# Small matrices and W_disp loaded through ScalarE's queue and converted there, displacement projected in two steps without a merged matrix

**Trace summary.** One profiled execution on the slowest core, in us unless ns is written; L12 is line 12 of the kernel. 1 busy time (PEld: TensorE's weight loads), 2 busy tenths in 40 slices (PEclk: granted clock), 3 DMA queues, 4 the chain that ended last, 5 costly groups with the idle time before them and its releaser, 6 DMA issues.

```text
span 825.4 us, 12727 instructions; the slowest of 8 cores (809.1 to 825.4 us)
## 1 busy us (share of the span) xinstructions
PE 523.3 (63%) x4105; PEld 262.6 (32%) x4105; DVE 630.6 (76%) x835; ACT 660.2 (80%) x699; POOL 138.2 (17%) x129
## 2 busy tenths in 40 slices
PE   0746426264785851574497758671587778896986
PEld 0422213021333320131143523330254353452653
DVE  4484533997979588878898988869998899775561
ACT  0497974999899999998879999989999999640321
POOL 3152020021010101220002024101200222111022
PEclk9978867565887975686689879875789899898999
DMA  9759883076220011976102029584304543739111
GB/s 186 120 93 172 203 154 88 0 150 132 64 52 1 26 52 19 175 144 133 41 14 64 27 58 211 106 151 102 65 23 69 115 114 62 155 57 179 43 52 51
DMA packets 148948, 76.84 MB, mean 93 GB/s; under 512 B 131523, under 2 KB 132947, under 8 KB 148628
## 3 DMA queue, kind: packets, MB, share of 16 engines
q1 hardware_dynamic: 141508, 64.59, 35.9%
q0 software_dynamic: 7376, 11.44, 9.2%
HBM read 44.33 MB, written 19.01 MB: 77 GB/s over the span
## 4 chain that ended last, share of the span: by engine, by line
ACT 25%; PE 23%; DVE 19%; issue 14%; DMA 14%; SPq 3%; POOL 1%; DVEq 1%; ACTq 0%; POOLq 0%
ACT s_ring L921 14%; DVE s_ring L724 9%; ACT s_ring L915 7%; PE ps_q L1126 4%; PE ps_q L1145 4%; DMA s_wb<-Ebuf 4%; PE ps_x L1076 3%; PE ps_q L1032 3%; PE ps_q L1157 3%; DMA s_bd<-BD 2%; DMA Ebuf<-s_w 2%; PE ps_q L1170 2%; DMA s_lnfm<-s_tokT 2%; DVE s_xk L808 2%; SPq L624 2%
## 5 line engine op out<-in xcount | busy, mean ns | idle before, releaser
L724 DVE TENSOR_TENSOR s_ring<-s_D 128x2048 bf16<-128x2048 bf16 x256 | 320.4, 1278 | 31.5 <-PE ps_x L1076 29.6
L921 ACT ACTIVATE s_ring<-s_ring,s_pcols 128x512 bf16<-128x512 bf16 (+1 forms) x384 | 297.4, 857 | 2.8 <-DVE s_ring L724 2.7
L915 ACT ACTIVATE s_ring<-s_ring,s_bdmgc 128x2048 bf16<-128x2048 bf16 x128 | 247.9, 1994 | 17.1 <-DVE s_ring L724 17.0
L1076 PE MATMUL ps_x<-s_ring,s_bd 128*32 128x256 bf16 (+1 forms) x1536 | 98.7, 371 | 191.7 <-ACT s_ring L921 98.8
L1076 PEld LDWEIGHTS ps_x<-s_ring,s_bd 128*32 128x32 bf16 x1536 | 35.4, 103 | 246.2 <-issue 244.3
L553 POOL TENSOR_TENSOR s_rs<-s_ve,s_mhalf 128x1 f32<-128x1 f32 (+2 forms) x34 | 37.5, 1102 | 448.5 <-DVE s_ve L680 448.5
L1126 PE MATMUL ps_q<-s_wcp,s_stage 128*128 128x512 bf16 x256 | 76.0, 455 | 15.9 <-DVE s_stage L782 15.9
L1145 PE MATMUL ps_q<-s_xk,s_wk 128*128 128x256 bf16 x512 | 70.9, 303 | 9.3 <-DVE s_xk L808 9.3
L1032 PE MATMUL ps_q<-s_wval,s_lnfm 128*128 128x512 bf16 x224 | 65.1, 448 | 12.9 <-DMA s_lnfm<-s_tokT 12.9
L541 POOL TENSOR_TENSOR s_x<-s_th,s_x 128x512 f32<-128x512 f32 x32 | 45.1, 1411 | 140.8 <-DVE s_th L826 140.7
L1170 PE MATMUL ps_q<-s_wv,s_kact 128*128 128x512 bf16 x256 | 65.7, 407 | 4.0 <-ACT s_kact L954 4.0
(11 more groups left out here) (104 smaller groups left out, 603.6 us busy)
## 6 DMA issues: line engine op xcount, KB each, us to landing
s_x<-xs SPq DMA_DIRECT2D x19, 512.0 KB, 5.7
out<-s_x SPq DMA_DIRECT2D x16, 512.0 KB, 3.2
s_xt<-xs SPq DMA_DIRECT2D x13, 512.0 KB, 4.9
VALbuf<-s_stage SPq DMA_DIRECT2D x16, 256.0 KB, 4.0
s_v<-VALbuf SPq DMA_DIRECT2D x16, 256.0 KB, 4.7
Ebuf<-s_w SPq DMA_DIRECT2D x16, 256.0 KB, 4.0
s_wval<-W_val POOLq DMA_DIRECT2D x8, 256.0 KB, 8.7
s_wcp<-W_cproj POOLq DMA_DIRECT2D x8, 256.0 KB, 7.3
```

Of the source, the lines that this page charges most:

```text
L724: e.tensor_tensor(AP(s_ring[:, :].tensor, ring(G), [[NR * 2048, 128], [2 * w, n], [w, 2], [1, w]]), AP(d, 2 * pi * DW + 1 + j0, [[row, 128 ...
L915: e.activation(out=at, in_=at, func=AF.Gelu, bias=s_bdmgc[:, 0:1]).then_inc(a_act, 1)
L921: k = e.activation(out=at, in_=at, func=AF.Gelu, bias=s_pcols[:, j:j + 1])
L1076: i = e.matmul(ps_x[32 * cg:32 * cg + 32, w * ht:w * ht + w], s_bd32[:, pi * 128 + v * 32:pi * 128 + v * 32 + 32], s_ring[:, at + ht * w:a ...
```

**Timings so far.**

| | before |
|---|---|
| time, median of 3 (lowest to highest) | 825.61 us (822.59 to 834.8) |
| profiled execution: time, span of its slowest core | 826.89 us, 825.4 us |
| spans of the 8 cores | 809.1 to 825.4 us |
| busy PE / DVE / ACT / POOL | 523.3 / 630.6 / 660.2 / 138.2 us |
| granted TensorE clock, mean of a core | 0.808 to 0.815 |
| GELU on ScalarE (L921 and L915) | 297.4 + 247.9 us |
| subtract on VectorE (L724) | 320.4 us |

**Computes.**

```python
disp = (x @ W_disp).reshape(B, T, nh, bd)             # x is layernormed; 1024 -> 16 heads of 16
val = (x @ W_val).reshape(B, T, nh, hs)               # 16 heads of 64
strain = disp_win - disp[:, :, :, None, :]            # window of 64 tokens
bond_act = gelu(strain @ W_strain + rel_emb @ W_pos)
damage_act = gelu(strain @ W_dmg + b_dmg)
logits = bond_act @ W_bond - 10 * sigmoid(damage_act @ W_dmg_out + b_dmg_out)
out = softmax(masked logits) applied to val_win, then @ W_cproj
x = x + out
xr, xk = mixes of layernorm(x) with the token before
x = x + sigmoid(xr @ W_r) * (square(relu(xk @ W_k)) @ W_v)
```

**Modification.** IDENT, W_disp, BDSD and BD32 are no longer converted by GpSimd's queue: ScalarE's queue loads them as f32, and ScalarE converts them to bf16. The merged matrix and the steps that built it are gone. The displacement is projected with W_disp alone ("disp"), copied to SBUF ("dispev", "disp0ev"), and multiplied by BDSD in a second step ("dsd", now one matmul per output instead of 16). Two x tiles of SyncE's queue move behind the small constants, and `plan` has other landing times.

```diff
-LANDING = {"trd": 4.5, "yrd": 4.5, "ldx": 5.0, "vst": 3.0, "dump": 3.5, "read": 3.0, "ldv": 3.3, "ldx1": 3.0, "ldx2": 4.5, "out": 3.0}
+LANDING = {"trd": 2.5, "yrd": 2.5, "ldx": 5.0, "vst": 4.0, "dump": 4.2, "read": 6.8, "ldv": 4.7, "ldx1": 3.0, "ldx2": 5.7, "out": 4.0}
...
             if c and ts % 2:
                 hf = ts // 2
+                begun = (("sub", BASE[c - 1] - 1), ("xarg",)) if c > 1 else ()
+                add(("disp", c, hf), "pe", 2.0, tuple(("trd" if by_dma(("lns", u)) else "lnev", u) for u in (t - 1, t)) + begun,
+                    ("Q",), (), 0.0, 10.0)
+                add(("dispev", c, hf), "dve", 0.69, (("disp", c, hf),), ("disp",), (("disp", c, hf),), 0.0, 10.0)
                 for pi in range(2):
-                    add(("dsd", c, hf, pi), "pe", 2.0, (("val", t, 1),) + ((("sub", BASE[c - 1] - 1), ("xarg",)) if c > 1 else ()), ("Q",),
-                        ("lnfm0", "lnfm1") if pi else (), 0.0, 10.0)
+                    add(("dsd", c, hf, pi), "pe", 0.35, (("dispev", c, hf), ("val", t, 1)), ("Q",),
+                        ("lnfm0", "lnfm1", "disp") if pi else (), 0.0, 10.0)
...
-        e.dma_start(out=s_ident[:, :], in_=dw["IDENT"][:, :]).then_inc(l_small, 16)
-        weights(s_wd, "W_disp", l_disp)
-        e.dma_start(out=s_bdsd[:, :], in_=dw["BDSD"][:, :]).then_inc(l_small, 16)
-        e.dma_start(out=s_bd32[:, :], in_=dw["BD32"][:, :]).then_inc(l_small, 16)
         e.wait_ge(v_init, 1)
...
-        for t in range(4):
+        for t in range(2):
             dst, s, _ = x_tile(t)
             e.dma_start(out=dst, in_=d_xs[64 + 128 * t:192 + 128 * t, :]).then_inc(s, 16)
...
+            elif nm == "dispev":
+                _, c, hf = st
+                b = filled(("disp", c, hf))
...
+                e.tensor_copy(s_disp[:, 0:512], BANK[b]).then_inc(free[b], 1)
...
+        e.dma_start(out=s_identf[:, :], in_=dw["IDENT"][:, :]).then_inc(l_ident, 16)
+        for h in range(2):
+            e.dma_start(out=s_wdf[:, 1024 * h:1024 * h + 1024].rearrange("p (b f) -> p b f", b=4),
+                        in_=AP(dw["W_disp"].tensor, 4 * h * 128 * 256, [[256, 128], [128 * 256, 4], [1, 256]])).then_inc(l_disp[h], 16)
+        e.dma_start(out=s_bdsdf[:, :], in_=dw["BDSD"][:, :]).then_inc(l_small, 16)
+        e.dma_start(out=s_bd32f[:, :], in_=dw["BD32"][:, :]).then_inc(l_small, 16)
...
+            elif nm == "cwd":
+                h = st[1]
+                e.wait_ge(l_disp[h], 16)
+                e.activation(out=s_wd[:, 1024 * h:1024 * h + 1024], in_=s_wdf[:, 1024 * h:1024 * h + 1024],
+                             func=AF.Copy).then_inc(a_wd, 1)
...
-        e.wait_ge(l_small, 48)
+        e.wait_ge(a_ident, 1)
...
+            elif nm == "disp":
+                _, c, hf = st
+                for t in (FIRST[c] + 2 * hf, FIRST[c] + 2 * hf + 1):
+                    e.wait_ge(*turned(("lns", t)))
+                b = empty(st)
+                for ht in range(2):
+                    for cb in range(8):
+                        i = e.matmul(BANK[b][:, 256 * ht:256 * ht + 256],
+                                     s_wd[:, cb * 256 + ht * 128:cb * 256 + ht * 128 + 128],
+                                     s_lnfm[:, cb * 256:cb * 256 + 256], start=(cb == 0), stop=(cb == 7))
+                i.then_inc(full[b], 1)
             elif nm == "dsd":
                 _, c, hf, pi = st
-                for t in (FIRST[c] + 2 * hf, FIRST[c] + 2 * hf + 1):
-                    e.wait_ge(*turned(("lns", t)))
-                b = empty(st)
-                for ht in range(2):
-                    k = 2 * pi + ht
-                    for cb in range(8):
-                        i = e.matmul(BANK[b][:, 256 * ht:256 * ht + 256],
-                                     s_wdsd[:, cb * 512 + k * 128:cb * 512 + k * 128 + 128],
-                                     s_lnfm[:, cb * 256:cb * 256 + 256], start=(cb == 0), stop=(cb == 7))
-                i.then_inc(full[b], 1)
+                b = empty(st)
+                d, n = USE[("disp", c, hf)]
+                e.wait_ge(free[d], n)
+                e.matmul(BANK[b], s_bdsd[:, 128 * pi:128 * pi + 128], s_disp[:, 0:512], start=True, stop=True).then_inc(full[b], 1)
```

More of the change, by code:

```diff
@@ L70, in add @@
         urgent[key] = rank
-    for ht in range(2):
-        add(("wdt", ht), "pe", 1.0, (), ("Q",), (), 12)
-        add(("wdtev", ht), "dve" if ht else "act", 0.9, (("wdt", ht),), (), (("wdt", ht),))
-    add(("pos",), "pe", 1.0, (("trl", TILES[0] - 1),), ("Q", "Q"))
+    add(("cident",), "act", 0.3, (), (), (), 8.0)
+    for h in range(2):
+        add(("cwd", h), "act", 1.0, (), (), (), 10.5 + 2.5 * h)
+    add(("csmall",), "act", 0.7, (), (), (), 12.0)
+    add(("pos",), "pe", 1.0, (("cwd", 1),), ("Q", "Q"))
     add(("posev",), "dve", 0.7, (("pos",), ("lns", TILES[0] - 1)), (), (("pos",),))
-    for i in range(8):
-        add(("wds", i), "pe", 0.4, (("wdtev", i // 4),), ("Q",))
-        add(("wdsev", i), "dve" if i % 2 else "act", 0.7, (("wds", i),), (), (("wds", i),))
     for G in range(NGR):
         (c, g, pi, q), m = group(G), G // 2
-        before = (("gelu", G - NR),) if G >= NR else (("wds", 7), ("posev",))
+        before = (("gelu", G - NR),) if G >= NR else (("posev",), ("csmall",))
         if G == BASE[c]:
@@ L116, in plan @@
             else:
-                add(("trl", t), "pe", 1.0, (("lns", t),), ("Q",), (("lns", t),), 0.0, 10.0)
+                add(("trl", t), "pe", 1.0, (("lns", t), ("cident",)), ("Q",), (("lns", t),), 0.0, 10.0)
                 add(("lnev", t), "act", 1.03, (("trl", t),), (), (("trl", t),), 0.0, 10.0)
@@ L126, in plan @@
                 hf = ts // 2
+                begun = (("sub", BASE[c - 1] - 1), ("xarg",)) if c > 1 else ()
+                add(("disp", c, hf), "pe", 2.0, tuple(("trd" if by_dma(("lns", u)) else "lnev", u) for u in (t - 1, t)) + begun,
+                    ("Q",), (), 0.0, 10.0)
+                add(("dispev", c, hf), "dve", 0.69, (("disp", c, hf),), ("disp",), (("disp", c, hf),), 0.0, 10.0)
                 for pi in range(2):
-                    add(("dsd", c, hf, pi), "pe", 2.0, (("val", t, 1),) + ((("sub", BASE[c - 1] - 1), ("xarg",)) if c > 1 else ()), ("Q",),
-                        ("lnfm0", "lnfm1") if pi else (), 0.0, 10.0)
+                    add(("dsd", c, hf, pi), "pe", 0.35, (("dispev", c, hf), ("val", t, 1)), ("Q",),
+                        ("lnfm0", "lnfm1", "disp") if pi else (), 0.0, 10.0)
                     add(("dsdev", c, hf, pi), "dve", 0.69 if pi or hf else 0.9, (("dsd", c, hf, pi),), (), (("dsd", c, hf, pi),), 0.0, 10.0)
         if c == 0:
-            for k in range(4):
-                add(("dsd0", k), "pe", 1.6, tuple(("lnev", t) for t in range(-1, TILES[0])) + (("wdsev", 6), ("wdsev", 7)), ("Q",), (), 0.0, 5.0)
-                add(("dsd0ev", k), "dve", 0.7, (("dsd0", k),), (), (("dsd0", k),), 0.0, 5.0)
+            for ht in range(2):
+                add(("disp0", ht), "pe", 1.3, tuple(("lnev", t) for t in range(-1, TILES[0])) + (("cwd", 1),), ("Q",), (), 0.0, 5.0)
+                add(("disp0ev", ht), "act" if ht else "dve", 0.6, (("disp0", ht),), (), (("disp0", ht),), 0.0, 5.0)
+            for k in (0, 2, 1, 3):
+                add(("dsd0", k), "pe", 0.25, (("disp0ev", k % 2), ("csmall",)), ("Q",), (), 0.0, 5.0)
+                add(("dsd0ev", k), "act" if k % 2 else "dve", 0.6, (("dsd0", k),), (), (("dsd0", k),), 0.0, 5.0)
     for c in range(NCH):
@@ L325, in sb @@
         return cx.enter_context(nc.sbuf_tensor(n, s, d))
-    s_wdsd = sb(ctx, "s_wdsd", [128, 4096], BF16)
+    s_wd = sb(ctx, "s_wd", [128, 2048], BF16)
+    s_bdsd = sb(ctx, "s_bdsd", [128, 256], BF16)
+    s_disp = sb(ctx, "s_disp", [128, 2 * LW], BF16)
     s_wval = sb(ctx, "s_wval", [128, 8192], BF16)
@@ L351, in build_nc @@
     ctxP = contextlib.ExitStack()
-    s_wd = sb(ctxP, "s_wd", [128, 2048], BF16)
-    s_wdT = sb(ctxP, "s_wdT", [128, 2048], BF16)
-    s_bdsd = sb(ctxP, "s_bdsd", [128, 256], BF16)
+    s_wdf = sb(ctxP, "s_wdf", [128, 2048], F32)
+    s_bdsdf = sb(ctxP, "s_bdsdf", [128, 256], F32)
+    s_bd32f = sb(ctxP, "s_bd32f", [128, 256], F32)
     s_relT = sb(ctxP, "s_relT", [16, 64], F32)
@@ L403, in build_nc @@
     free = {k: sem(f"free_{k}") for k in BANK}
-    l_disp, l_small, l_const, l_zero = sem("l_disp"), sem("l_small"), sem("l_const"), sem("l_zero")
+    l_disp, l_small, l_const, l_zero = [sem(f"l_disp{i}") for i in range(2)], sem("l_small"), sem("l_const"), sem("l_zero")
+    l_ident, l_mu = sem("l_ident"), sem("l_mu")
     l_wt = {nm: sem("l_" + nm) for nm in ("W_val", "W_cproj", "W_kT", "W_rT", "W_vT", "MASK")}
@@ L415, in build_nc @@
     v_mix, v_xarg, v_xmax, v_xw = sem("v_mix"), sem("v_xarg"), sem("v_xmax"), sem("v_xw")
+    a_ident, a_wd, a_small = sem("a_ident"), sem("a_wd"), sem("a_small")
     a_act, a_tanh, a_exp, a_kr, a_xg, a_xt, a_xe = (
@@ L458, in room_for @@
         if st[0] == "lns" and t >= FIRST[1] + 2 and t % 2 == 0:
```

(95 more changed lines are left out.)

**Forecast.** ScalarE was taken to bound the middle of the kernel. From 825.6 us, 9 us at the start and a net 5 us at the chunk starts (10 saved against 4.8 of copies) were taken off: 812 us, range 798 to 827.

**After the run.** New time over old: 1.0144, so slower.

| | before | after |
|---|---|---|
| time, median of 20 runs (lowest to highest) | 825.25 us (821.28 to 836.1) | 836.94 us (833.02 to 847.54) |
| ratio to before, 95% interval | 1 | 1.0144 (1.012 to 1.0169) |
| span of the profiled execution, slowest core | 825.4 us | 833.8 us |
| busy PE / DVE / ACT | 523.3 / 630.6 / 660.2 us | 519.8 / 631.8 / 660.8 us |

The changed kernel is slower by 1.4%, and the busy times hardly moved. Ratios leave disturbed runs out, so they differ a little from the quotient of the medians.

The account below looks back on a forecast made before the run.

Parts of the forecast that it names:

- 9 us kept of the start: Kernel start: first GELU 15 us earlier, third 3.4 us; with later weight transfers coming sooner, 9 us gained.
- The loads land in 14 us: Kernel start: 2.6 MB of early x tiles, W_disp and small matrices take 14 us at 186 GB/s.
- the first displacement takes half its 4.5 us: Kernel start: the change halves the 4.5 us of displacement matmuls ahead of the first GELU.
- 10 us saved at the chunk starts: Chunk starts, three VectorE waits totalling 25.7 us: matmuls per half fall from 8.7 to about 5.3 us, saving 10 us.
- 4.8 us for seven copies: VectorE at the chunk starts: seven new copies of 0.68 us cost 4.8 us against the saving.
- The sentence on the other side: Strongest slower way: new order meets two more 8.6 us waits, start keeps 4 us: 843 us; slower by over 2%: 0.07.

Follow-up runs that it names:

- new ones alone: The kernel before with nothing but the new landing times in the planner, merged matrix and GpSimd loads kept: 835.43 us beside 822.62.
- one put back: The changed kernel with the landing time of the skewed read of the weights' buffer put back from 6.8 to 3.0 us: 852.79 us.
- one dependency more: The changed kernel with the displacement matmuls of a pair of tiles planned behind that pair's value matmuls: 839.73 us, ratio to before 1.0183.

**Why the prediction was wrong.**

The main cause of the slowdown: the planner, given other steps, other durations and other landing times, put the whole program into another order, and in that order the feed-forward work behind the last GELU takes longer. That stretch went from 107.7 to 116.7 us; TensorE was busy 3.8 us longer in it and idle 5.2 us longer. The old kernel forced into the new order, with nothing else changed, took 836.07 us beside 824.21 (ratio 1.0157, 1.0098 to 1.0215), and its loss stood behind the last GELU: that one ended at 711.0 us, before at 710.9, and 118.0 us followed it. The changed kernel forced into the old order took 828.84 us, a loss of 0.48% (0.16 to 0.80), with 108.6 us there. By the medians of these runs two thirds of the 1.44%, or more, are order; what stays in the old order belongs to the rest of the change, the new loads and the second step.

The prediction said 812 us, a range of 798 to 827, with 0.55 for a change within 2% and 0.07 for slower by more; the time was 836.94 us. The order explains only a part of these 25 us. The prediction credited 14 us up to ScalarE's last GELU, 9 at the start and 5 at the starts of the chunks, and nothing behind it. The last GELU ended 2.3 us later than before, which is 16 us of the miss, and the stretch behind it grew by 9.0 us. The 14 us did not come in the old order either: there the last GELU ended 4.7 us later than before. The terms, one by one:

- **"9 us kept of the start."** The first GELU was to come 15 us earlier; the late landing of W_val was to leave 3.4 us of that, and earlier transfers of the later weights were to raise them to 9. The first GELU moved from 39.05 to 29.75 us on the profiled core, 9.3 us, and the third from 43.33 to 39.66, 3.7 us, close to the 3.4. The step that failed was to raise the 3.4 us to 9. GpSimd issued W_cproj from 46.93 us on instead of 47.96 and W_kT from 55.43 instead of 58.55, but W_rT only at 70.77 instead of 69.05. In the old order the lead was 0.7 us by the 17th of the 256 subtracts (67.7 for 68.4 us). In the order that the change brought it was a lag of 6.8 us: TensorE stood 11.8 us at a displacement step that the planner, reckoning that its transposed tile lands in 2.5 us, had placed ahead of the value matmuls. With that step put back behind them the 17th subtract came at 70.5 us instead of 75.2. The first four such transposes took 4.2 to 18.9 us, and 3.1 to 19.0 in the kernel before.
- **The loads land in 14 us, and the first displacement takes half its 4.5 us.** Neither held, and the first GELU came 9.3 us earlier and not 15. The last small matrix, BD32, landed at 18.3 us. The second half of W_disp landed at 15.5 us and was converted at 18.98, since ScalarE's list has the small matrices ahead of it. The 16 displacement matmuls took 4.43 us, as the 32 had. The statistics of the first full x tile, which waited for its landing, began at 11.26 us instead of 7.71: in the first 12 us SyncE's queue moved 1.27 MB beside 1.00 of ScalarE's, where it had moved 1.91 beside 0.20 of GpSimd's. The Trainium skill, page "DMA: Bandwidth & Descriptors", section "Issuing engines are not separate DMA queues", says that transfers started by different engines run on the same 16 DMA engines and interleave; this trace agrees, by those 3.55 us.
- **"10 us saved at the chunk starts."** VectorE had waited 25.7 us in three waits at the projection, and each was to lose 3.4 us of matmuls. Nothing was saved, and two readings were wrong. The 25.7 us were one wait of 24.14 us and two of 1.05 and 0.47. And the 273 ns of a matmul were added up as if each began when the last had ended: 32 of them took 3.67 us, not 8.7, and the 16 in the changed kernel forced into the old order took 1.92, so that the halving was worth 1.8 us. Only the last 2.0 of the 24.14 us were merged projection; TensorE's wait of 12.88 us for a transposed tile and 6.5 us of value matmuls stood ahead of it. In the changed kernel VectorE waited 36.0 us at this place, in three waits, and TensorE 38.9 us for transposed tiles. Behind the longest of these waits the 16 matmuls ran at a granted clock of 0.50 and took 3.57 us, as long as the 32 at 1.00. In the old order the same places cost 24.8 us at the new copy and 4.4 us at the old ones.
- **"4.8 us for seven copies."** Right in size: seven of 0.685 us, 4.8 us. They may be the 0.48% that stays in the old order, where the last GELU ended 4.7 us later than before, but that was not shown: ScalarE, from the first GELU to the last, was idle 58.1 us there and 45.7 before (medians of the cores), so it lost 12.4 us and had started 8.8 us earlier; which of the copies, the later transfers and the second step's latency did it was not separated.
- **From the last GELU to the end nothing changes.** This was never said and was assumed: all terms were summed up to ScalarE's last GELU and the sum was put down to the end. The stretch grew by 9.0 us, most of the 11.7 us by which the kernel got slower. The sentence on the other side did name an order derived anew, and its 843 us came nearer than the 812, but by luck: it looked for two more waits of 8.6 us at the chunk starts, an average of three waits of which none was near 8.6, and not for a longer end.

Four more orders, each from an edit of the planner's input (old landing times, new ones alone, one put back, one dependency more), ended their last GELU between 706.9 and 714.4 us and had 114.4 to 131.2 us behind it. Not one of the orders derived anew had a last stretch as short as the 107.7 us of the kernel before. Which step of the order makes the end long is read from the trace and not shown by an experiment of its own: the first product of the feed-forward blocks waited for mixed tokens 15.4 us in three waits, before 3.1 us in one. That the mix of one block moved behind the softmax maxima is not enough of an explanation. With the old landing times put back in the changed kernel that mix stood ahead of them again and the block's first product followed at once, yet the stretch took 115.1 us, with 11.3 us of waits at the two blocks behind it.

**What to carry to other kernels.**

Where a planner with estimated durations fixes the order, a local change is two changes, and the second touches stages that the first never did. Price the new order by itself: hold the old order with the new steps put in, and the new order with the old steps, before crediting or blaming the step. And follow a gain past the engine that bounds the middle: what runs after that engine's last instruction may be bounded by another one, and has a length of its own.

Two smaller ones. Look at waits singly before dividing their sum: here one of three held 24.1 of 25.7 us. And price a group of matmuls by the stretch that it takes, at the clock that it will run at, not by adding up the durations of single ones, which overlap.

**What the runs showed of the hardware that was not expected.**

- Tile transposes by DMA landed 3.1 us after issue late in the span. While the weights came in, the second and the fourth (issued at 52 and 115 us) took 16.2 and 18.9 us in the changed kernel, 21.8 and 16.4 us in the old order, and 19.0 and 17.1 us in the kernel before: one number for a landing time cannot serve both stages.
- The 16 displacement matmuls over 320 columns at 22 us took 4.43 us, 277 ns each, where 32 of the same shape, from 32.45 us on, had taken 4.51 us before, 141 ns each, at a granted clock of 1.00, the upper level of 2.4 GHz. The view of the granted clock prints 1.00 for the stretch of the 16, but the trace of that core has no clock entry before 27.1 us, when they were over: the 1.00 is no reading there. That they ran at the lower level, 1.2 GHz, is an estimate from their durations, which are twice those at the upper.
- The value matmuls behind W_val took 6.23 us for 3.61. There the record does show the lower level: 0.50 from 35 to 39 us, after TensorE had stood 7.75 us. Starting the displacement earlier left a gap before the next work, and 2.6 us of the lead went into the slower clock.
- The same at a chunk start: after 17.3 us of waiting, 16 displacement matmuls took 3.57 us at a granted clock of 0.50. In the kernel before, where they stood behind the value matmuls, 32 of that shape took 3.67 us at 1.00; in the changed kernel forced into the old order, 16 behind the value matmuls took 1.92 us. The step that stands first behind the wait runs at the lower level in both: before, it was the 16 value matmuls, 6.54 us at 0.54. So the displacement, moved there, gave up what the halving had saved.
